# Gate/up pieces 1, 3 and 5 of a batch in the bank of the weighted values

## The chip, the cores and the metric

The kernel runs on one core of a Trainium2 chip. The metric is the device time of one execution in microseconds, the median of several runs. A core has TensorE (matrix products, which write to eight banks of PSUM), VectorE, ScalarE and GpSimd, and a queue of DMA transfers issued by SyncE. Each engine works through its own list of instructions in order, and they wait for one another by semaphores.

## What is computed

A transformer block with 16 batches of 256 tokens and 256 features: modulated layer norm, attention with 16 heads of 16, and a second layer norm with a feed-forward part of 8 experts (256 to 512 to 256), weighted per token by a top-p router.

```python
h = _layernorm(x, axis=-1) * (1 + ca) + sa
x = x + ga * attention(h, w_qkv, b_qkv, w_o, b_o)
h = _layernorm(x, axis=-1) * (1 + cb) + sb
# experts:
for e in range(8):
    g = silu(x @ gate_w[e].T)
    u = x @ up_w[e].T
    out = out + (g * u @ down_w[e].T) * w[:, e:e+1]
x = x + gb * out
```

## The kernel before

Products that need float32 precision are made of three float16 matmuls (high by high, high by low, low by high), hence the pairs of tiles with _h and _l.

The kernel has two stages. **Stage one** goes through the batches, one iteration per batch c, and does in one iteration parts of four batches: layer norm and q, k, v of the next one (n = c + 1), scores, exponentials and weighted values of c itself, the output projection, second layer norm and router of the last one (o = c - 1), and the first two experts, called early, of the one before it (a = c - 2). Iterations -3 to 3 and 14 to 17 are written out, and 4 to 13 are a loop of two iterations each, an even and an odd one. **Stage two** does the other six experts over blocks of 512 tokens.

The early experts' gate and up products of a batch are eight **pieces** (0 to 3 of expert 0, 4 to 7 of expert 1). Each piece is 12 matmuls of 256 columns: six for gate into the left half of a bank, six for up into the right half. For each piece ScalarE takes the tanh (th_e, tanh_piece, L547), VectorE makes from it sg_e (L855) and hf_e (L860, gated_piece), both of which read the bank, ScalarE copies hf_e to float16 (hid_eh, L554) and GpSimd makes the low half (hid_el, L451). The semaphore hfe_ready counts the finished hf_e, and gate_up_piece waits for it before it writes the bank again. early_down then makes the down products.

The eight PSUM banks in stage one: 0 to 3 hold scores and transposed scores of a pair of heads (even pairs in 0 and 1, odd ones in 2 and 3; L1154 and L1173); 4 holds the weighted values of two groups of heads (weighted_values, L1190), which VectorE turns into tq by a transpose (turned, L896, semaphore tq_ready); 5 holds the early pieces; 6 holds layer norm 1's transpose, k, v, output projection and router; 7 holds q, the maxima's transpose, layer norm 2's transpose and early_down.

VectorE's maxima of a pair of heads (mx, L886) read the banks of the scores. scores(c, pair) waits for the maxima of the pair two before it, whose banks it writes. TensorE's order in an iteration, as far as it matters here: piece 0, the transposes of layer norm 1 (L1200), scores of pairs 2 and 3, piece 1, scores 4, q (q_or_k(0), which waits for hl, the low half of h made by GpSimd, L459), piece 2, scores 5, k, piece 3, scores 6, v, scores 7, piece 4, output projection, the maxima's transpose (L1262), piece 5, early_down(0), transposed scores 0 and 1, piece 6, transposed scores 2, weighted values 0, transposed scores 3 and 4, piece 7, transposed scores 5, weighted values 1, and so on. VectorE's order around the start: hf_e of piece 0, rp (L819), maxima 2, rec (L915), at (L920, two products), aT (L925), sg_e and hf_e of piece 1, maxima 3 and 4, piece 2's sg_e and hf_e, maxima 5, route_order (L825 to L828), piece 3's sg_e and hf_e.

Of the kernel before, what the change touches and what calls it, by code (L numbers as in the profile page):

```python
# [53 lines left out]
CHUNKS = EARLY * IJ  # L54
# [22 lines left out]
def wait(engine, sem, value):  # L77

    if isinstance(value, int) and value <= 0:
        return  # L80
    engine.wait_ge(sem, value)


def adaln_block(nc, x, wqkv_t, bqkv_p, wo_t, b_o, router_t, gate_t, up_t, down_t, c_t, wmod, out):
    with ExitStack() as ctx:
# [3 lines left out]
        def sem(name):  # L89
            return ctx.enter_context(nc.semaphore(name))  # L90
# [142 lines left out]
        s = {n: sem(n) for n in names}  # L233
# [9 lines left out]

        def early_bank(c, i):

            return 5 if c.real or i % 2 == 0 else 0

        def down_bank(c, e):

# [265 lines left out]
        def _(act):  # L515
# [26 lines left out]
            def tanh_piece(c, a, i):  # L542

                if a.real:
                    wait(act, s["gue_done"], CHUNKS * a.n + i + 1)
                    wait(act, s["sge_ready"], CHUNKS * a.n + i)
                    act.activation(th_e[:, :], bank[:, early_bank(c, i), 0:S], ACT.Tanh, scale=0.5 / GU_SCALE).then_inc(s["the_ready"], 1)  # L547
# [158 lines left out]
        def _(dve):  # L706
# [142 lines left out]
            def gated_piece(c, a, i):  # L849

                if a.real:
                    wait(dve, s["the_ready"], CHUNKS * a.n + i + 1)

                    wait(dve, s["hfe_ready"], CHUNKS * a.n + i)
                    dve.scalar_tensor_tensor(out=sg_e[:, :], in0=th_e[:, :], scalar=1.0, in1=bank[:, early_bank(c, i), 0:S],  # L855
                                             op0=ALU.add, op1=ALU.mult).then_inc(s["sge_ready"], 1)
                    wait(dve, s["sge_ready"], CHUNKS * a.n + i + 1)

                    wait(dve, s["hidel_ready"], CHUNKS * a.n + i - 1)
                    dve.scalar_tensor_tensor(out=hf_e[:, i % 2, :], in0=sg_e[:, :], scalar=0.5 / GU_SCALE ** 2,  # L860
                                             in1=bank[:, early_bank(c, i), S:2 * S], op0=ALU.mult, op1=ALU.mult).then_inc(s["hfe_ready"], 1)
# [188 lines left out]
        def _(pe):  # L1050
# [34 lines left out]
            def product(dst, weights, moving, pieces):  # L1085

                terms = [pair for k in range(pieces) for pair in passes(*weights(k), *moving(k))]
                for i, (w, a) in enumerate(terms):
                    mm = pe.matmul(dst, w, a, start=(i == 0), stop=(i == len(terms) - 1))  # L1089
                return mm  # L1090

            def iteration(c):
                n, o, a = c.at(1), c.at(-1), c.at(-2)

                def gate_up_piece(i):

                    if a.real:
                        e, j = i // IJ, i % IJ
                        wait(pe, s["wgu_l"], i + 1)
                        if i == 0:  # L1100
                            wait(pe, s["h2h_ready"], a.n + 1)
                            wait(pe, s["h2l_ready"], a.n + 1)


                        spare = early_bank(c, i) != 5
                        wait(pe, s["hfe_ready"], CHUNKS * a.n + i - (0 if c.real or i == 0 else 1))
                        if spare:
                            wait(pe, s["exp_done"], PAIRS * B)
                        elif i == 0 and not o.real:

                            wait(pe, s["acc_ready"], CLEARED + TT * EARLY * a.n)
                        tokens = bass.ds(S * a.n, S)
                        for g in range(2):
                            mm = product(bank[:, early_bank(c, i), g * S:(g + 1) * S],
                                         lambda k: (gu_h[:, e, j, (g * KD + k) * P:(g * KD + k + 1) * P],
                                                    gu_l[:, e, j, (g * KD + k) * P:(g * KD + k + 1) * P]),
                                         lambda k: (h2h[:, k, tokens], h2l[:, k, tokens]), KD)
                        mm.then_inc(s["gue_done"], 1)
# [59 lines left out]
                def weighted_values(group):  # L1178

                    if not c.real:  # L1180
                        return
                    wait(pe, s["exp_done"], PAIRS * c.n + 2 * (group + 1))
                    if group == 0:
                        wait(pe, s["v_ready"], TT * (c.n + 1))
                    if group % 2 == 0:

                        wait(pe, s["tq_ready"], 2 * c.n + group // 2)
                    for t in range(TT):
                        for i in range(4):
                            mm = pe.matmul(bank[VW * i:VW * (i + 1), 4, (group % 2) * S:(group % 2 + 1) * S],  # L1190
                                           vx[:, c.par, t, 4 * group + i, :], prob[:, group % 2, i, t, :],
                                           start=(t == 0), stop=(t == TT - 1), skip_group_check=True,
                                           tile_position=(0, VW * i))
                    mm.then_inc(s["pv_done"], 1)
# [107 lines left out]


                gate_up_piece(0)
                ln1_transposed()
                scores(c, 2)
                scores(c, 3)
                gate_up_piece(1)
                scores(c, 4)
                q_or_k(0)  # L1310
                gate_up_piece(2)
                scores(c, 5)
                q_or_k(1)
# [22 lines left out]
                gate_up_piece(6)  # L1336
                scores_transposed(2)
                weighted_values(0)
                scores_transposed(3)
                scores_transposed(4)  # L1340
                gate_up_piece(7)
                scores_transposed(5)
                weighted_values(1)
                ln2_transposed()
                scores_transposed(6)
                weighted_values(2)
                scores_transposed(7)
                if isinstance(c.n, int) and c.n == -1:
# [89 lines left out]
```

## Time and profile before

| | |
|---|---|
| median of 3 runs | 1399.42 us (1399.05 to 1399.66) |
| profiled execution | 1399.36 us, of it span 1397.7 us |
| TensorE matmul busy | 1304.3 us, 93% |
| TensorE weight load busy | 830.1 us, 59% |
| VectorE busy | 999.4 us, 72% |
| ScalarE busy | 584.6 us, 42% |
| GpSimd busy | 276.9 us, 20% |

The span is the time between the first and the last instruction; the rest of the execution lies around it. Busy time of TensorE counts a matmul from its start to its modelled end, and matmuls overlap, so 93% is not TensorE at its peak: a matmul of 256 columns is listed with 0.27 us, but the next one starts 0.11 us after it. A row of the timeline names its start, its length, engine, line, the tiles and in brackets how long the engine had been idle and what ended this. L12 is line 12 of the kernel before. An iteration of the loop takes about 36 us, and batch c of stage one starts near 99 us for c = 2.

### The profile page before, as it was taken

How to read it: one execution, taken by the hardware profiler on the slowest of the kernel's cores; microseconds unless marked ns; L12 is line 12 of the kernel's file. 1: busy time of each engine (PE TensorE's matmuls, PEld its weight loads, DVE VectorE, ACT ScalarE, POOL GpSimd, SP SyncE). 2: the span in 40 equal slices, each digit the busy share in tenths (PEclk: the TensorE clock that was granted, in tenths of full speed). 3: DMA queues.
4: the chain of work that ended last, by engine and by line, in shares of the span. 5: the costliest groups of instructions: out<-in, count | busy, mean ns of one | idle time of the engine just before them, and what ended most of it. 6: DMA issues, size and time to landing. Idle time of an engine off the chain costs nothing.

```text
span 1397.7 us, 28409 instructions
## 1 busy us (share of the span) xinstructions
PE 1304.3 (93%) x10124; PEld 830.1 (59%) x10124; DVE 999.4 (72%) x1907; ACT 584.6 (42%) x1069; POOL 276.9 (20%) x325
## 2 busy tenths in 40 slices
PE   4779999999999999889999999999999999999997
PEld 3246666666666666565656665666566666666565
DVE  4478888888888888767666666766666676666677
ACT  3455555555555555434323332333333333333322
POOL 4134334444444433231000000000000000000332
PEclk9589999999999999999999999999999999999999
DMA  6422222222222223101000100000010002000222
GB/s 194 102 65 65 66 66 66 64 64 64 64 64 64 57 59 94 34 9 46 0 0 1 45 0 0 33 12 0 0 45 0 0 0 90 0 0 1 76 89 92
DMA packets 81519, 62.57 MB, mean 45 GB/s; under 512 B 7072, under 2 KB 75584, under 8 KB 81472
## 3 DMA queue, kind: packets, MB, share of 16 engines
q1 hardware_dynamic: 81472, 61.95, 16.9%
q8 instruction: 29, 0.48, 0.1%
q14 instruction: 18, 0.15, 0.0%
HBM read 44.99 MB, written 16.81 MB: 44 GB/s over the span
## 4 chain that ended last, share of the span: by engine, by line
PE 77%; DVE 12%; issue 5%; ACT 3%; DMA 1%; SPq 1%; POOL 0%; DVEq 0%; ACTq 0%
PE bank L1089 71%; PE bank L1190 3%; DVE sg_e L855 2%; PE bank L1154 2%; DVE mx L886 1%; DVE hf_e L860 1%; ACT prob L567 1%; DVE bn L780 1%; ACT th_e L547 1%; DVE at L920 1%; PE bank L1173 1%; DVE tq L896 1%; DVE acc L871 1%; DVE parts L787 1%; DVE parts L784 1%
## 5 line engine op out<-in xcount | busy, mean ns | idle before, releaser
L1089 PE MATMUL bank<-h2h,gu_h 128*128 (+2 forms) x1280 | 431.5, 337 | 31.0 <-DVE hf_e L860 27.3
L1089 PE MATMUL bank<-h2h,gu_l 128*128 (+2 forms) x1280 | 430.6, 336 | 0.0
L1089 PE MATMUL bank<-h2l,gu_h 128*128 (+2 forms) x1280 | 430.6, 336 | 0.0
L1020 DVE SCALAR_TENSOR_TENSOR prob<-prob,bank 128x512 f32<-128x512 f32 x192 | 131.4, 684 | 113.8 <-ACT prob L689 113.8
L1089 PE MATMUL bank<-dn_h,qst 128*128 128x256 f16 x768 | 209.3, 273 | 0.9 <-issue 0.9
L1089 PE MATMUL bank<-dn_h,kst 128*128 128x256 f16 x768 | 209.3, 273 | 0.0
L1089 PE MATMUL bank<-dn_l,qst 128*128 128x256 f16 x768 | 209.3, 273 | 0.0
L1089 PEld LDWEIGHTS bank<-h2h,gu_h 128*128 128x128 f16 x1280 | 124.9, 98 | 138.6 <-issue 30.6
L689 ACT ACTIVATE prob<-bank 128x512 f32<-128x512 f32 x192 | 113.5, 591 | 196.2 <-PE bank L1089 195.7
L1089 PEld LDWEIGHTS bank<-h2h,gu_l 128*128 128x128 f16 x1280 | 125.2, 98 | 96.4
L1089 PEld LDWEIGHTS bank<-h2l,gu_h 128*128 128x128 f16 x1280 | 125.3, 98 | 79.6
L886 DVE TENSOR_REDUCE mx<-bank 128x4 f32<-128x1024 f32 x128 | 152.7, 1215 | 12.5 <-PE bank L1154 12.4
L503 POOL TENSOR_TENSOR vx<-acc,at 128x512 f32<-128x512 f32 x14 | 17.8, 1294 | 718.7 <-DVE acc L1011 718.7
L567 ACT ACTIVATE prob<-bank 128x1024 f32<-128x1024 f32 x128 | 127.3, 1024 | 32.9 <-PE bank L1173 32.9
L691 ACT ACTIVATE qst<-q 128x512 f16<-128x512 f32 x96 | 60.4, 629 | 157.7 <-DVE q L1023 157.7
L691 ACT ACTIVATE qst<-hT 128x512 f16<-128x512 f32 x96 | 60.4, 629 | 147.9 <-DVE hT L1023 147.9
L1026 DVE TENSOR_TENSOR kst<-hT,qst 128x512 f16<-128x512 f32 x96 | 74.5, 776 | 66.8 <-ACT qst L691 66.8
L1026 DVE TENSOR_TENSOR kst<-q,qst 128x512 f16<-128x512 f32 x96 | 66.5, 693 | 66.8 <-ACT qst L691 66.8
L451 POOL TENSOR_TENSOR hid_el<-hf_e,hid_eh 128x256 f16<-128x256 f32 x128 | 88.6, 692 | 126.4 <-ACT hid_eh L554 126.4
L1089 PEld LDWEIGHTS bank<-dn_h,qst 128*128 128x128 f16 x768 | 75.1, 98 | 24.9 <-issue 1.2
L554 ACT ACTIVATE hid_eh<-hf_e 128x256 f16<-128x256 f32 x128 | 52.9, 413 | 88.2 <-DVE hf_e L860 87.6
L1089 PEld LDWEIGHTS bank<-dn_l,qst 128*128 128x128 f16 x768 | 75.1, 98 | 23.7
(140 smaller groups left out, 1991.4 us busy)
## 6 DMA issues: line engine op xcount, KB each, us to landing
qst<-q_scratch SPq DMA_DIRECT2D x96, 64.0 KB, 3.0
kst<-k_scratch SPq DMA_DIRECT2D x96, 64.0 KB, 3.1
xa<-in_x SPq DMA_DIRECT2D x16, 256.0 KB, 3.8
staged<-in_gate_t SPq DMA_DIRECT2D x8, 512.0 KB, 3.7
staged<-in_up_t SPq DMA_DIRECT2D x8, 512.0 KB, 4.6
staged<-in_down_t SPq DMA_DIRECT2D x8, 512.0 KB, 5.6
xr<-in_x SPq DMA_DIRECT2D x16, 256.0 KB, 2.7
residual<-xr SPq DMA_DIRECT2D x16, 256.0 KB, 3.2
```

Source lines behind the costliest of these rows:

```text
L451: pool.tensor_tensor(hid_el[:, i // IJ, i % IJ, :], hf_e[:, i % 2, :], hid_eh[:, i // IJ, i % IJ, :], ALU.subtract).then_inc(s["hidel_read ...
L554: act.activation(hid_eh[:, i // IJ, i % IJ, :], hf_e[:, i % 2, :], ACT.Copy).then_inc(s["hideh_ready"], 1)
L567: act.activation(prob[:, pair // 2 % 2, r:r + 2, :, :].rearrange("p a b c -> p (a b c)"), bank[:, r:r + 2, :].rearrange("p a b -> p (a b)" ...
L689: act.activation(th[j % 2], bank[:, 2 * (j % 2), :], ACT.Tanh, scale=0.5 / GU_SCALE).then_inc(s["th_ready"], 1)
L691: act.activation(hid_h[:, par, j, :], hf[j % 2], ACT.Copy).then_inc(s["hidh_ready"], 1)
L855: dve.scalar_tensor_tensor(out=sg_e[:, :], in0=th_e[:, :], scalar=1.0, in1=bank[:, early_bank(c, i), 0:S], op0=ALU.add, op1=ALU.mult).then ...
L886: dve.tensor_reduce(mx[:, :, :, pair].rearrange("p t o -> p o t"), bank[:, r:r + 2, :].rearrange("p o (t s) -> p o t s", t=TT), AX.X, ALU. ...
L1020: dve.scalar_tensor_tensor(out=sg[j % 2], in0=th[j % 2], scalar=1.0, in1=bank[:, 2 * (j % 2), :], op0=ALU.add, op1=ALU.mult).then_inc(s["s ...
L1026: dve.tensor_tensor(hid_l[:, par, j, :], hf[j % 2], hid_h[:, par, j, :], ALU.subtract).then_inc(s["hidl_ready"], 1)
L1089: mm = pe.matmul(dst, w, a, start=(i == 0), stop=(i == len(terms) - 1))
L1154: mm = pe.matmul(bank[:, 2 * (pair % 2) + odd, t * S:(t + 1) * S], qst[rows, c.par, pair, t * P:(t + 1) * P], kst[rows, c.par, pair, :], s ...
L1190: mm = pe.matmul(bank[VW * i:VW * (i + 1), 4, (group % 2) * S:(group % 2 + 1) * S], vx[:, c.par, t, 4 * group + i, :], prob[:, group % 2, ...
```

## The change

A bank is chosen per piece by early_bank. While an iteration has attention to do (c is real, 0 to 15), pieces 1, 3 and 5 now go to bank 4 and the others stay in bank 5. Outside it (iterations 16 and 17) nothing changes. The waits follow the banks: piece 1 waits for the last transpose of bank 4 of the batch ahead (tq_ready) instead of hf_e of piece 0; pieces 2 to 6 wait for one hf_e fewer, that is for the one of the piece before the last; piece 7 waits as before, since 6 and 7 are both in bank 5. The weighted values of group 0, which write bank 4 after piece 5, wait in addition for six hf_e. The order of instructions on all engines is the same.

```diff
         def early_bank(c, i):
 
-            return 5 if c.real or i % 2 == 0 else 0
+            if c.real:
+                return 4 if i in (1, 3, 5) else 5
+            return 5 if i % 2 == 0 else 0
...
-                        spare = early_bank(c, i) != 5
-                        wait(pe, s["hfe_ready"], CHUNKS * a.n + i - (0 if c.real or i == 0 else 1))
+                        spare = not c.real and early_bank(c, i) != 5
+                        if c.real and i == 1:
+                            wait(pe, s["tq_ready"], 2 * c.n)
+                        else:
+                            wait(pe, s["hfe_ready"], CHUNKS * a.n + i - (1 if 0 < i < 7 or not c.real and i > 0 else 0))
...
                     if group % 2 == 0:
 
                         wait(pe, s["tq_ready"], 2 * c.n + group // 2)
+                    if group == 0 and a.real:
+                        wait(pe, s["hfe_ready"], CHUNKS * a.n + 6)
```

TensorE's list at the start of weighted_values(0), loop's odd iteration, before (32x256 is one head's weighted values):

```order
L1173 MATMUL bank<-qst,kst 128x256 [waits exp_done]
L1173 MATMUL bank<-qst,kst 128x256 x3
L1190 MATMUL bank<-prob,vx 32x256 [waits tq_ready,v_ready,exp_done]
L1190 MATMUL bank<-prob,vx 32x256 x7
L1173 MATMUL bank<-qst,kst 128x256 [waits exp_done]
```

The same place now:

```order
L1178 MATMUL bank<-qst,kst 128x256 [waits exp_done]
L1178 MATMUL bank<-qst,kst 128x256 x3
L81 REGISTER_ALU [waits tq_ready,v_ready,exp_done]
L1197 MATMUL bank<-prob,vx 32x256 [waits hfe_ready]
L1197 MATMUL bank<-prob,vx 32x256 x7
```

Nothing has moved; the wait for hfe_ready is new and brings a register operation of its own ahead of the matmul.

## Rows read from the trace of the kernel before

**Rows 1.** Busy time by stretch: length, busy us (count) per engine, clock, DMA.
```profile
core 0: us, PE busy (x) PEld busy (x) DVE busy (x) ACT busy (x) POOL busy (x), PEclk, DMA share, GB/s
55.00:91.00 36.00, 26.05 (x206) 11.54 (x202) 22.54 (x38) 18.30 (x27) 8.06 (x9) 0.64 0.45 111
199.00:235.00 36.00, 33.06 (x345) 22.87 (x345) 30.45 (x69) 20.39 (x41) 14.31 (x18) 1.00 0.29 64
```

**Rows 2.** Waits of TensorE, 130 to 490: us in total, times, longest.
```profile
PE bank L1089 <- DVE hf_e L860: 16.5, 29, 1.2
```

**Rows 3.** Timeline of TensorE, odd batch c = 5, and c = 7's piece 2.
```profile
start us, us, engine line op out<-in xcount [idle before <-releaser]
208.84 0.28 PE L1089 MATMUL bank<-h2h,gu_h 128*128 x1 [0.50 <-DVE hf_e L860]
...
210.05 0.27 PE L1089 MATMUL bank<-h2h,gu_l 128*128 x1
210.25 0.39 PE L1154 MATMUL bank<-kst,qst 48*128 48x256 f16 x4
211.34 0.28 PE L1089 MATMUL bank<-hh,wq_h 128*128 128x256 f16 x1 [0.69 <-POOL hl L459]
...
213.55 0.28 PE L1089 MATMUL bank<-h2h,gu_h 128*128 x1 [0.73 <-DVE hf_e L860]
...
214.96 0.39 PE L1154 MATMUL bank<-kst,qst 48*128 48x256 f16 x4
...
229.54 1.07 PE L1190 MATMUL bank<-prob,vx 128*32 128x256 f32 x16 [0.15 <-ACT prob L567]
...
231.66 0.28 PE L1089 MATMUL bank<-h2h,gu_h 128*128 x1 [0.50 <-DVE hf_e L860]
...
285.63 0.28 PE L1089 MATMUL bank<-h2h,gu_h 128*128 x1 [0.72 <-DVE hf_e L860]
```

**Rows 4.** Timeline of VectorE in the same odd batch.
```profile
210.30 1.69 DVE L920 TENSOR_TENSOR at<-tq,rec 128x256 f32<-128x256 f32 x2
...
213.07 0.42 DVE L860 SCALAR_TENSOR_TENSOR hf_e<-sg_e,bank 128x256 f32<-128x256 f32 x1
213.41 2.35 DVE L886 TENSOR_REDUCE mx<-bank 128x4 f32<-128x1024 f32 x2
...
218.92 0.42 DVE L855 SCALAR_TENSOR_TENSOR sg_e<-th_e,bank 128x256 f32<-128x256 f32 x1 [0.59 <-ACT th_e L547]
```

**Rows 5.** The chain that ended last: start, us, what; between these TensorE alone.
```profile
213.55 1.48 PE bank L1089 x12
...
223.17 1.33 PE bank L1089 x12
```

**Rows 6.** Timeline: scores 5 and maxima 3, even batch 6, then c = 2.
```profile
249.51 1.22 DVE L886 TENSOR_REDUCE mx<-bank 128x4 f32<-128x1024 f32 x1
...
251.07 0.39 PE L1154 MATMUL bank<-kst,qst 48*128 48x256 f16 x4
...
106.35 1.22 DVE L886 TENSOR_REDUCE mx<-bank 128x4 f32<-128x1024 f32 x1
...
107.98 0.39 PE L1154 MATMUL bank<-kst,qst 48*128 48x256 f16 x4
```

**Rows 7.** Timeline early in the run: a reduction, and scores that waited for it.
```profile
68.41 1.23 DVE L886 TENSOR_REDUCE mx<-bank 128x4 f32<-128x1024 f32 x1 [0.27 <-PE bank L1154]
...
69.69 0.61 PE L1154 MATMUL bank<-kst,qst 48*128 48x256 f16 x4 [0.89 <-DVE mx L886]
```

**Rows 8.** Timeline of batch c = 15, VectorE and TensorE.
```profile
569.50 0.76 DVE L920 TENSOR_TENSOR at<-tq,rec 128x256 f32<-128x256 f32 x2
...
571.69 2.35 DVE L886 TENSOR_REDUCE mx<-bank 128x4 f32<-128x1024 f32 x2
...
573.32 0.39 PE L1154 MATMUL bank<-kst,qst 48*128 48x256 f16 x4
...
576.89 0.42 DVE L855 SCALAR_TENSOR_TENSOR sg_e<-th_e,bank 128x256 f32<-128x256 f32 x1 [0.32 <-ACT th_e L547]
```

## The prediction

> **What bounds the kernel now.** I read the table of busy time by stretches first. In a steady stretch of stage one TensorE is busy 33.06 us of 36.00 and VectorE 30.45 us, at a granted clock of 1.00 [rows 1]: two engines are near full, and neither is the bound alone. So the question is which of them ends each wait. The table of waits says that between 130 and 490 us TensorE waited 29 times for hf_e, 16.5 us in all [rows 2]. The change aims at this row: an early piece may not be written before VectorE has finished hf_e of the piece ahead, since all eight share bank 5.
>
> Then the timeline of TensorE in one odd batch of the loop (c = 5) [rows 3]. Three gaps wait for hf_e: 0.50 us ahead of piece 1 (208.84), 0.73 us ahead of piece 2 (213.55), 0.50 us ahead of piece 7 (231.66). The reader should see what stands right behind each. Piece 1 is followed by scores of pair 4 (210.25) and then by 0.69 us of waiting for hl (211.34). Piece 2 is followed by scores of pair 5 (214.96), and from 213.55 the chain that ended last runs on TensorE alone, to piece 5 at 223.17 and 1.33 us on [rows 5]; after it come the tanh and the gating of piece 5. That piece 2 starts late is therefore paid in full by the batch, and what starts earlier than 213.55 is not.
>
> **The change part by part.**
> *Piece 1* waits for the transpose of bank 4 of the batch ahead instead of hf_e of piece 0. That transpose is ahead of piece 0's gating on VectorE, so the wait is met and the 0.50 us goes. But pair 4's scores wait for the maxima of pair 2, and q for hl at 211.34, whose makers (ScalarE's copy, GpSimd's subtraction) take nothing from piece 1. The 0.50 us becomes waiting at q. Worth to the batch: 0.
>
> *Piece 2* now goes to bank 5 with only piece 0's hf_e needed. It starts when q's 12 matmuls are issued: 211.34 + 12 x 0.11 = 212.7 instead of 213.55, and its 12 matmuls are issued by 214.1. What is late next is pair 5's scores: they overwrite the banks that the maxima of pair 3 read, and that reduction starts at 213.41, right behind hf_e of piece 1 (213.07 to 213.49) [rows 4]. One such reduction takes 1.22 us [rows 6], so it ends at 214.63. TensorE's answer to a finished reduction can be read once where nothing else hid it: the reduction ended at 68.41 + 1.23 = 69.64 and scores started at 69.69 [rows 7], 0.05 us. So pair 5's scores start at 214.68 instead of 214.96: **0.28 us**. The same in an even batch: 249.51 + 1.22 + 0.05 = 250.78 instead of 251.07, 0.29 us; in the unrolled batch c = 2: 106.35 + 1.22 + 0.05 = 107.62 instead of 107.98, 0.36 us [rows 6].
>
> *Does the 0.28 us reach the end of the batch?* All behind pair 5's scores runs without a TensorE wait up to piece 5 [rows 5], so each is 0.28 us earlier if nobody else gets late. The nearest other engine is VectorE ahead of piece 3's gating: the gating starts at 218.92 after 0.59 us of waiting for the tanh, so VectorE is free at 218.33 [rows 4]. That tanh stands in ScalarE's row behind the copies of k, which TensorE releases, so it moves with TensorE; 0.59 us of cover are enough for 0.28. Behind it VectorE waits again for tanh of piece 5, and TensorE for hf_e of piece 6 (0.50 us at 231.66, unchanged: pieces 6 and 7 stay together in bank 5); these are the same chain, moved as a whole.
>
> *Pieces 3, 4, 5 and 6* start in the odd batch with no wait for hf_e (the chain runs through them [rows 5]; piece 6 comes after), so their weaker waits are worth 0 before, and only keep TensorE free once it runs 0.28 us earlier.
>
> *The added wait* in weighted_values(0) for six hf_e (piece 5) stands ahead of the exponentials' consumers: the weighted values of group 0, then pair 3 and 4 of the transposed scores, then piece 7. Piece 5's gating is over well before: it follows 224.52, the tanh behind the chain's 223.17 + 1.33, and the weighted values start at 229.54. It costs no waiting. It does add a register operation in the loop's odd batches. No row shows that one alone; between nothing and the 0.15 us that TensorE waits there now [rows 3] I take 0.1. Piece 7 waits 0.50 us behind it, so it is hidden; without that cover it would cost 5 x 0.1 = 0.5 us.
>
> *The last batch with attention*, c = 15, has no q, k, v to fill TensorE. Pair 5's scores: 571.69 + 1.22 + 0.05 = 572.96 instead of 573.32, 0.36 us; later the idle 0.32 us of VectorE ahead of piece 3's gating (576.89) goes as well, as piece 3 no longer waits for piece 2's hf_e. From there VectorE's row holds the pace [rows 8]. These are the same time seen at two places, not two gains: 0.3 at least, and 0.9 if piece 5's earlier start counted too. I take 0.4.
>
> **Sum.** 5 x 0.28 + 5 x 0.29 (loop) + 3 x 0.36 (c = 2, 3, 14) + 0.4 (c = 15) = 1.40 + 1.45 + 1.08 + 0.40 = 4.3 us. Batches 0 and 1 have no early pieces, 16 and 17 keep their waits, stage two is only moved. The profiled execution took 1399.36 us (span 1397.7 and 1.66 outside), so 1395.0; the median of before is 0.06 higher: **1395.1 us**. Bounds: the answer to the reduction could be as slow as 0.20 us, the distance from piece 1's last matmul to pair 4's scores that is seen where weights of another height are loaded (210.05 to 210.25 [rows 3]). Then a batch of the loop gains 0.13, the sum is 10 x 0.13 + 3 x 0.21 + 0.3 = 2.2 us and the time 1397.2. Upwards, 0.05 more per batch and 0.9 in the last: 5.5 us, 1393.9.
>
> **A rule weighed.** What the rows show is that the gap ahead of piece 2 is 0.73 us, and that the reduction which pair 5's scores need ends 1.08 us after that gap's end. The Trainium skill ("Perfetto Trace Analysis", Optimizing Tensor Performance) says that independent matmul groups should go round several PSUM banks, so that reading one out lies beside the next group's matmuls. By that rule, which this change follows, the whole waits at pieces 1 and 2 would be saved.
>
> **The rivals.**
> (a) *Full release.* If TensorE set the pace by itself, a batch would gain 0.50 + 0.73 = 1.23 us, 14 batches 17 us: 1382. Against it: pair 4's and pair 5's scores wait for VectorE, which works without a gap from hf_e of piece 1 (213.07) through the reductions to 218.33. Chance 0.04. The rule named above would give this time.
> (b) *The next wait takes most of it.* VectorE's own pace up to the maxima of pair 3 is untouched. If pair 5's scores answer late (0.13 us a batch, above), or VectorE's or GpSimd's operations stretch by 0.1 us as they now lie beside others, 2 us stay: 1397.4, within 0.2%. Such stretching is in the trace: VectorE's two products at<-tq,rec took 1.69 us in batch 5, where GpSimd's subtraction of hl lies beside them [rows 4], and 0.76 us in batch 15, which has no hl [rows 8]. For it: ScalarE's tanh of piece 1 and TensorE's piece 2 get new neighbours. Against it: nothing of GpSimd's is moved ahead of the maxima of pair 3. Chance 0.15.
> (c) *Slower: the clock falls.* TensorE's idle time is put elsewhere: now one gap of about 1.0 us ahead of q and one of 0.6 us ahead of pair 5's scores. In the stretch from 55 to 91 us the granted clock was 0.64, that is partly at the level of 1.2 GHz instead of 2.4, with TensorE busy 26.05 of 36 us [rows 1]. One fall over the run of matmuls from 213.55 to 224.50 [rows 5] would make 11 us into 22 at half the clock: 1395.1 + 11 = 1406. It decides from about 7 us of such matmuls on. Against it: TensorE's idle time in sum shrinks, and with gaps of 0.69 and 0.73 us so close together the clock is 1.00 today. Chance 0.05.
> (d) *The change doesn't do it.* If the transpose of bank 4 were late, piece 1 would wait for it, and piece 2 behind it: 1399.4. That transpose is done before piece 0 gives its first tanh. Chance 0.02.
>
> **How the numbers follow.** The forecast has 0.74. A measurement of this kernel can tell 0.2%, 2.8 us, from no change, so the line lies at 1396.6. The forecast's own case and (a) are on the faster side: 0.78; (b) and (d) within: 0.17; (c) slower: 0.05. The range runs from 1393.6 to 1398.0: it takes in the bounds 1393.9 and 1397.2 and the middle of (b), and leaves out (a), (c) and (d), 0.11, and the far part of (b).
>
> **What would show it.** In the profile after: no gap for hf_e ahead of pieces 1 and 2; piece 2 about 0.9 us earlier than now after hl; a new wait of about 0.6 us, pair 5's scores for mx; the wait for hl grown to about 1 us; 0.50 us ahead of piece 7 as before; ScalarE's k and VectorE's piece 3 nearer by 0.28, that is VectorE's wait for that tanh 0.3 instead of 0.59; and two batches of the loop, from piece 2 to piece 2, 71.5 us instead of 285.63 - 213.55 = 72.08 [rows 3]. The forecast is wrong if pair 5's scores don't follow the maxima of pair 3 by 0.05 us, if VectorE's reductions grow, or if the clock of a stage-one stretch is under 1.00.

## Result: 1391.43 us, 8.1 us less, and the profile after

| | before | after |
|---|---|---|
| median, 6 runs each | 1399.54 us | 1391.43 us |
| lowest to highest | 1398.86 to 1401.34 | 1390.97 to 1395.24 |
| ratio | 1 | 0.9947 (0.9932 to 0.9962) |
| span of the profiled execution | 1397.7 us | 1389.3 us |

The forecast was 1395.1 us with a range from 1393.6 to 1398.0. The time lies below the range, and the gain is nearly double the forecast one. The ratio is that of the means; by the means the gain is 7.4 us.

The timeline of TensorE after, in the same odd batch c = 5 as [rows 3] (start, us, engine, line, operation, tiles, count, in brackets the idle time before and what ended it):

```profile
202.80 0.28 PE L1091 MATMUL bank<-h2h,gu_h 128*128 x1
...
204.60 0.39 PE L1159 MATMUL bank<-kst,qst 48*128 48x256 f16 x4 [0.31 <-DVE mx L888]
205.87 0.28 PE L1091 MATMUL bank<-hh,wq_h 128*128 128x256 f16 x1 [0.88 <-POOL hl L461]
...
207.19 0.27 PE L1091 MATMUL bank<-h2h,gu_h 128*128 x1
...
209.21 0.39 PE L1159 MATMUL bank<-kst,qst 48*128 48x256 f16 x4 [0.55 <-DVE mx L888]
...
225.89 0.28 PE L1091 MATMUL bank<-h2h,gu_h 128*128 x1 [0.43 <-DVE hf_e L862]
```

And VectorE beside it, which answers to [rows 4]:

```profile
207.59 0.42 DVE L862 SCALAR_TENSOR_TENSOR hf_e<-sg_e,bank 128x256 f32<-128x256 f32 x1
207.93 2.35 DVE L888 TENSOR_REDUCE mx<-bank 128x4 f32<-128x1024 f32 x2
...
213.16 0.42 DVE L857 SCALAR_TENSOR_TENSOR sg_e<-th_e,bank 128x256 f32<-128x256 f32 x1 [0.31 <-ACT th_e L549]
```

The gaps ahead of pieces 1 (202.80) and 2 (207.19) are gone. Two waits for mx stand in their place, 0.31 us for pair 4's scores and 0.55 us for pair 5's, and the wait for hl has grown to 0.88 us. The reduction that pair 5's scores need ends at 207.93 + 1.22 = 209.15, and they start 0.06 us later. VectorE's wait ahead of piece 3's gating has fallen from 0.59 to 0.31 us, by 0.28.

The waits of TensorE between 126 and 482 us, the answer to [rows 2]:

```profile
PE bank L1091 <- POOL hl L461: 9.7, 10, 1.2
PE bank L1159 <- DVE mx L888: 8.3, 20, 0.9
PE bank L1091 <- DVE hf_e L862: 4.0, 9, 0.5
```

Of the 16.5 us for hf_e, 4.0 are left, those ahead of piece 7. But 8.3 us of waiting for mx are new and 2 us for hl have been added: most of what was taken away came back under another name.

**Where the 8.4 us of span are.** The operation rec of VectorE (L915, now L917) runs once per batch, so its starts mark the batches. The first of these rows is before, the second after, both batch c = 2, the first batch that has any early piece:

```profile
102.91 0.34 DVE L915 RECIPROCAL rec<-tq 128x32 f32<-128x32 f32 x1
```

```profile
98.77 0.34 DVE L917 RECIPROCAL rec<-tq 128x32 f32<-128x32 f32 x1
```

At this mark the changed kernel is already 4.1 us ahead, and at the mark of batch c = 1, ahead of every piece, 4.0 us (65.59 against 69.55): in a part of the program whose instructions and waits are the same in both. From mark c = 2 to mark c = 15 it takes 461.78 instead of 466.21 us, 4.4 us less; from c = 15 to 16, 32.02 instead of 31.80; from there to the end 796.7 us in both. So the gain is in two places, and only the second was forecast. The busy time by stretches of the changed kernel, then of the one before (length, busy us and count of TensorE, its weight loads, VectorE, ScalarE and GpSimd, granted clock, share of DMA, GB/s), shows what differs in the first:

```profile
56.00:64.00 8.00, 5.64 (x76) 2.50 (x76) 3.85 (x6) 4.95 (x6) 0.00 (x0) 1.00 0.83 200
64.00:72.00 8.00, 5.63 (x40) 3.21 (x40) 7.68 (x10) 3.55 (x8) 2.21 (x2) 0.79 0.27 91
```

```profile
56.00:64.00 8.00, 6.53 (x54) 2.11 (x50) 1.69 (x4) 4.66 (x5) 0.00 (x0) 0.50 0.92 185
64.00:72.00 8.00, 6.23 (x42) 2.67 (x43) 6.23 (x8) 1.90 (x4) 1.15 (x1) 0.50 0.33 113
```

Before, TensorE ran at 1.2 GHz through the whole of 56 to 72 us; after, it had 2.4 GHz from 56 to 64.

### The profile page after: what moved, and what is told of

The parts are those of the page before. It is cut to its first block, busy times and chain, and to the rows that moved or that the text cites. A ratio compares the mean times of both kernels' runs of the same rounds, so it can differ in the third digit from the quotient of the medians.

```text
span 1389.3 us, 28418 instructions
## 1 busy us (share of the span) xinstructions
PE 1298.4 (93%) x10124; PEld 832.3 (60%) x10124; DVE 998.9 (72%) x1907; ACT 582.9 (42%) x1069; POOL 276.7 (20%) x325
## 4 chain that ended last, share of the span: by engine, by line
PE 76%; DVE 13%; issue 5%; ACT 3%; DMA 2%; SPq 1%; DVEq 0%; POOL 0%; ACTq 0%
PE bank L1091 69%; PE bank L1197 3%; DVE mx L888 3%; DVE sg_e L857 2%; PE bank L1159 2%; ACT prob L569 1%; ACT th_e L549 1%; DVE bn L782 1%; DVE at L922 1%; DVE hf_e L862 1%; PE bank L1178 1%; DVE tq L898 1%; DMA qst<-nm 1%; DVE acc L873 1%; DVE parts L789 1%
```

## The experiments

"Two iterations" below is the time from a mark to the next but one in the loop (72.08 us before, 71.5 after), worked out from the starts of rec.

### Is the start chance?

Both kernels were run again, unchanged.

> The kernel before, unchanged, to see how much its own executions differ at the start. Theory A (a chance state at the start): the filling iterations up to batch 2 run partly at 1.2 GHz, and how much of them differs from execution to execution whatever the kernel; then some executions have the short start that the changed kernel's trace shows (about 4 us less, mean clock 0.987 instead of 0.982) and come near 1395.3, others stay at 1399.4. Theory B (the start belongs to the change): all executions of this kernel are at 1399 to 1401 and none is near 1395. A loop iteration takes 36.04 us in both.

> The changed kernel, unchanged, beside the kernel before on the same chip. Theory A: executions fall into two groups, near 1391.2 with a mean clock of 0.987 and near 1395 with 0.982; the steady part differs from before by 10 x 0.29 + 3 x 0.36 + 0.4 = 4.4 us in either, and the rest is the start. Theory B: all are near 1391. A loop iteration takes 35.75 us in both.

Measured: the kernel before again 1399.1 us (1396.58 to 1402.57, 11 runs) beside 1399.31 (29 runs); the changed one 1393.33 (1390.88 to 1396.43, 6 runs), ratio 0.9956 (0.9941 to 0.9972). The profiled execution of the kernel before reached mark c = 2 at 99.10 us this time, at 102.91 the first time, with this stretch:

```profile
56.00:64.00 8.00, 5.83 (x80) 2.44 (x76) 3.34 (x6) 4.95 (x6) 0.00 (x0) 0.99 0.90 193
```

The changed kernel's reached the mark at 103.17 this time and at 98.77 before, and had this in the same stretch:

```profile
56.00:64.00 8.00, 6.63 (x56) 2.38 (x60) 2.56 (x4) 4.12 (x5) 0.00 (x0) 0.50 0.97 218
```

So both kernels have the short and the long start, and in these four traces the short one has a clock of 0.99 or 1.00 in this stretch and the long one 0.50. Theory A stands for the size: four microseconds of the start belong to no program. The steady part, c = 2 to 15, is 466.15 against 462.07 us.

> The changed kernel, unchanged, again beside the kernel before, for the spread of its start. Theory A (chance): over this and the earlier runs the share of executions with the short start (mean clock 0.984 or more) is the same in both kernels, about one in four, and within each kind of start the two kernels differ by 4.4 to 5.5 us. Theory B: the changed kernel has the short start more often, as so far (7 of 12 against 11 of 63).

> The changed kernel again, for the share of executions with the short start. Chance: near the share of the kernel before in the same rounds, and over all runs it falls to a third or less. A property of the change: again near one half.

> As the run before it: chance gives near the share of the kernel before, a property of the change gives one half. The mean difference to before is 4.4 to 4.9 us for equal shares and 6 for the shares seen so far.

Measured: 1395.09 (10 runs, ratio 0.9962), 1394.58 (6, 0.9966) and 1394.65 us (6, 0.9959). Over all 34 runs of the changed kernel the median is 1394.7 us and the mean 5.6 us under the mean of the 83 runs of the kernel before (4.8 to 6.3 by resampling). Within the short starts the means differ by 5.4 us, within the long ones by 4.8. The first measurement's 8.1 us had four short starts of six against none of six. The short start was seen in 12 of 34 runs (up to 1392.1 us) of the changed kernel and 14 of 83 (up to 1397.6) of the kernel before; in the last two of these experiments it was 2 of 12, beside 1 of 11 of the kernel before in the same rounds. A kernel shown further down, with the changed kernel's banks and the old waits, had it in 2 of 12 runs. The share fell towards the other's, but whether it is the same stays open.

### The start taken out

```diff
+                def extra(count):
+                    for _ in range(count):
+                        pe.matmul(bank[:, 5, 0:S], wq_h[:, 0, 0:P], wq_h[:, 0, 0:S], start=True, stop=True)
...
+                    filling = isinstance(c.n, int) and c.n < 2
+                    if filling:
+                        if c.n == 0 and pair == 0:
+                            wait(pe, s["gr_ready"], 1)
+                        extra(50 if c.n == 0 and pair == 0 else 4)
...
+                    if isinstance(c.n, int) and c.n < 2:
+                        extra(24 if pair == 0 else 4)
```

> The kernel before with extra matmuls that nobody reads (into bank 5, 50 ahead of the first scores, 4 ahead of every scores and transposed scores of batches 0 and 1, 24 ahead of the wait for nm), so that TensorE does not stand still in the filling iterations. Theory A (the start's length hangs on TensorE's clock there, and falls by chance): the clock stays near 2.4 GHz up to batch 2, the executions lie closer together than the 6 us of before, and the time falls to 1390 to 1396. Rival: the start waits for transfers and VectorE and the extra work only adds, 1400 to 1410. The loop iteration stays at 36.04.

> The changed kernel with the same extra matmuls. Theory A: with the start's chance taken out, the difference to the kernel before with the extra matmuls is the steady part alone, 4.4 us (4.0 to 4.8). Theory B (the change also shortens the start): the difference is 6 to 8 us.

Measured: 1393.9 us (1392.75 to 1394.18) for the kernel before with the extra matmuls, 1389.05 (1387.88 to 1389.57) for the changed one. The spread of six runs is 1.4 and 1.7 us instead of some 6, and the difference of the means is 4.8 us (4.2 to 5.4). From the stretches of the changed kernel with the extra matmuls, for the two above:

```profile
56.00:64.00 8.00, 7.68 (x88) 3.81 (x80) 4.78 (x7) 3.64 (x5) 0.00 (x0) 1.00 0.97 229
64.00:72.00 8.00, 6.75 (x63) 4.52 (x61) 7.53 (x9) 3.82 (x8) 2.48 (x3) 1.00 0.20 60
```

Matmuls whose result nobody reads make the kernel before 5.5 us faster: TensorE no longer drops to 1.2 GHz while it waits for transfers and VectorE. The kernel before with them has a clock of 1.00 from 56 to 64 us too, reaches mark c = 2 at 97.48 and takes 466.11 us from there to c = 15, as without them. The Trainium skill ("TensorE: Matmul & The Clock Gate", Part 1) says that the clock is granted by how busy the array has lately been; the stretch from 56 to 64 us agrees, with 0.50 in the long start and 1.00 with the extra matmuls.

Theory A's 4.4 us lie within the interval, theory B's 6 to 8 do not. So 4.8 us is the best figure for the change itself. The two profiled executions differ by 5.3 us: 4.25 between c = 2 and c = 15, 0.1 from there to 16, and 1.0 ahead of mark c = 2 (97.48 against 96.47), which no run took apart.

### Which of the moves is it?

```diff
-                return 4 if i in (1, 3, 5) else 5
+                return 4 if i == 1 else 5
...
-                            wait(pe, s["hfe_ready"], CHUNKS * a.n + i - (1 if 0 < i < 7 or not c.real and i > 0 else 0))
+                            wait(pe, s["hfe_ready"], CHUNKS * a.n + i - (1 if i == 2 or not c.real and i > 0 else 0))
```

> Only piece 1 goes to bank 4; pieces 3 and 5 stay in bank 5 with their old waits. Theory A (the gain of the steady part is the wait ahead of piece 2, bounded by the maxima of pair 3): piece 2 starts without waiting, pair 5's scores wait for mx about 0.5 us, a loop iteration takes 35.75 to 35.9 us; up to 0.15 of the 0.29 may be lost as piece 3 now has to wait for hf_e of piece 2 (which ended 0.06 us ahead of it before). Rival (all three moves work together): 36.0, no gain from one alone.

Measured: 1399.83 us, ratio 1.0007 (0.9997 to 1.0018); two iterations 72.02 us, so 0.03 of the 0.29 us an iteration are left. I had expected up to half of it to go, and nearly all went. TensorE's timeline says why:

```profile
213.36 0.39 PE L1159 MATMUL bank<-kst,qst 48*128 48x256 f16 x4 [0.55 <-DVE mx L888]
...
215.33 0.28 PE L1091 MATMUL bank<-h2h,gu_h 128*128 x1 [0.15 <-DVE hf_e L862]
```

Pair 5's scores start early as in the changed kernel, but piece 3 now waits for piece 2's hf_e (214.85 + 0.42 = 215.27), which follows the maxima of pair 4 on VectorE and has not moved. In the kernel before this wait was hidden by less than 0.1 us. Whether piece 3's freed wait is worth anything without piece 1's, the next kernel shows.

```diff
-                return 4 if i in (1, 3, 5) else 5
+                return 4 if i in (3, 5) else 5
...
-                        if c.real and i == 1:
-                            wait(pe, s["tq_ready"], 2 * c.n)
-                        else:
-                            wait(pe, s["hfe_ready"], CHUNKS * a.n + i - (1 if 0 < i < 7 or not c.real and i > 0 else 0))
+                        wait(pe, s["hfe_ready"], CHUNKS * a.n + i - (1 if 3 <= i < 7 or not c.real and i > 0 else 0))
```

> Only pieces 3 and 5 go to bank 4, piece 1 stays in bank 5 and piece 2 keeps its wait for hf_e of piece 1. Theory: nothing in the loop had to wait for hf_e ahead of pieces 3 to 6, so a loop iteration stays at 36.04. Rival (the second bank helps by itself wherever it is used): 35.9 or less.

Measured: 1399.4 us (one run), two iterations 72.08, as expected. The freed waits of pieces 3 to 6 are worth nothing in the loop by themselves; the gain needs piece 1's move and the freed wait ahead of piece 3 together.

```diff
-                        if c.real and i == 1:
-                            wait(pe, s["tq_ready"], 2 * c.n)
-                        else:
-                            wait(pe, s["hfe_ready"], CHUNKS * a.n + i - (1 if 0 < i < 7 or not c.real and i > 0 else 0))
+                        wait(pe, s["hfe_ready"], CHUNKS * a.n + i - (0 if c.real or i == 0 else 1))
```

> Pieces 1, 3 and 5 go to bank 4 as in the changed kernel, with all the old waits for hf_e kept. Theory A (the loop's gain comes from the waits and not from the place): 36.04 us per loop iteration, or 0.01 more for the added wait, and 1399.4 if the start is the long one, 1395.3 if it is the short one. Rival (reading one bank while TensorE writes another one costs or saves something): an iteration other than 36.04. If the start's length goes with the program's text and not with chance, this kernel tells whether the banks are what does it.

Measured: 1399.19 us, ratio 0.9997 (0.9989 to 1.0006), two iterations 72.07. The place of the pieces costs and saves nothing; the waits do it. This kernel has the added wait of the weighted values as well, and its price can be read in the even batch c = 6:

```profile
265.95 1.07 PE L1194 MATMUL bank<-prob,vx 128*32 128x256 f32 x16 [0.34 <-ACT prob L569]
267.88 0.28 PE L1091 MATMUL bank<-h2h,gu_h 128*128 x1 [0.32 <-DVE hf_e L862]
```

The kernel before has 0.23 and 0.43 us at these two places: 0.1 us more ahead of the weighted values, 0.1 less ahead of piece 7, hidden. In the odd batches of this kernel nothing is added there (0.15 us as before), while in the changed kernel it is the odd ones that have 0.08 more (0.23) and the even ones nothing. What decides this is not known.

### Is the maxima of pair 3 the new bound?

```diff
-                                      bank[:, r:r + 2, :].rearrange("p o (t s) -> p o t s", t=TT),
+                                      bank[:, r:r + 2, :].rearrange("p o (t s) -> p o t s", t=TT)[:, :, :, 0:S // 2 if pair == 3 else S],
```

> The kernel before with the maxima of pair 3 taken over half of the tokens only (the row maxima of that pair are then of half the keys), which takes some 0.5 us from VectorE at the place where the changed kernel's pair-5 scores wait. Theory: in the kernel before these scores stand behind piece 2 and piece 2 behind hf_e of piece 1, which comes ahead of that reduction, so nothing is gained: 36.04 us per loop iteration. Rival (VectorE's load sets the pace in both): 35.5.

> The changed kernel with the same halved reduction. Theory: the new wait of pair 5's scores for mx goes, they start 0.2 us after piece 2's last matmul, about 0.46 to 0.55 us earlier, and a loop iteration takes 35.25 us as long as VectorE's and ScalarE's work ahead of piece 3's gating leaves room (0.3 us of wait were left there, and the shorter reduction gives 0.5 more). Rival (something else holds at the same time as mx): 35.6 or more.

Measured (one run each): 1400.9 and 1403.79 us; two iterations 72.07 and 72.90. In the kernel before the shorter reduction gains nothing, as expected. In the changed kernel the wait for mx ahead of pair 5's scores was gone, and yet the iteration became 0.7 us longer instead of 0.5 shorter: my theory fell here. The rival's number (35.6 or more) was met, but another wait that merely held the pace would have left the iteration at 35.75, not made it longer. VectorE's rows, and GpSimd's beside them:

```profile
255.53 0.28 DVE L827 TENSOR_TENSOR ties<-rp 128x128 f32<-128x128 f32 x1
255.73 1.25 DVE L828 TENSOR_TENSOR before<-rp 128x128 f32<-128x128 f32 x1
256.90 0.76 DVE L830 TENSOR_TENSOR ties<-ties,earlier 128x128 f32<-128x128 f32 x1
```

```profile
255.55 1.27 POOL L470 TENSOR_TENSOR kl<-k,kh 128x512 f16<-128x512 f32 x1 [1.02 <-ACT kh L620]
256.79 0.71 POOL L453 TENSOR_TENSOR hid_el<-hf_e,hid_eh 128x256 f16<-128x256 f32 x1
```

A product of 0.28 us took 1.25, from 255.73 to 256.98, and ended 0.16 us after the GpSimd subtraction beside it (255.55 + 1.27 = 256.82). The next one, of 0.28 us elsewhere, took 0.76 and ended 0.16 us after the subtraction beside it. With scores 5 earlier, k and so kl came earlier, and ran into route_order. The Trainium skill ("SBUF — State Buffer", Who interferes with whom) says that a VectorE instruction with two inputs in SBUF contends with a GpSimd instruction that reads SBUF, and that a reduction never does. The rows agree: the two products are stretched, while the two reductions at 213.41 in [rows 4] take 2.35 us as everywhere, with GpSimd's hid_el beside them from 214.02 on. The next kernel tests it by moving route_order out of the way.

```diff
-                maxima(c, 5)
                 route(route_order)
+                maxima(c, 5)
```

> The changed kernel with the maxima of pair 3 over half of the keys as before, and route_order ahead of the maxima of pair 5 instead of behind them. Theory (the loss of the halved reduction came from route_order's float32 products, which met GpSimd's kl and took 1.25 and 0.76 instead of 0.28 us): they are back at 0.28 us each, and a loop iteration takes 35.2 to 35.5 instead of 36.45. Rival (the earlier scores themselves cost it): it stays above 36.

Measured (one run): 1386.69 us; two iterations 70.43 us, 35.2 each.

```profile
249.16 0.28 DVE L828 TENSOR_TENSOR before<-rp 128x128 f32<-128x128 f32 x1
```

The products are back at 0.28 us, GpSimd's kl starts 0.5 us after the last of them has ended (250.11), and pair 5's scores have no wait for mx. One exchange of VectorE's list turned a loss of 0.7 us an iteration into a gain of 0.5. Both halves of the theory stand now: the maxima of pair 3 were the bound in the changed kernel, and GpSimd beside route_order is what an earlier kl costs. The exchange with the maxima left whole was not run; in the changed kernel's loop route_order's products take 0.28 us each, so it had no collision there to remove.

### A version that beats both

```diff
                 route(route_probabilities)
                 maxima(c, 2)
+                gated_piece(c, a, 1)
+                maxima(c, 3)
+                route(route_order)
                 if o.real:
...
-                gated_piece(c, a, 1)
-                maxima(c, 3)
-                maxima(c, 4)
                 gated_piece(c, a, 2)
+                maxima(c, 4)
                 maxima(c, 5)
-                route(route_order)
                 gated_piece(c, a, 3)
```

> The changed kernel with the extra matmuls of the filling iterations, and with VectorE's list in another order: hf_e of piece 1 and the maxima of pair 3 ahead of rec, at and aT, route_order right behind them, piece 2's gating ahead of the maxima of pairs 4 and 5. Theory: the new wait of pair 5's scores for mx goes (the maxima are ready before piece 2 is), the products at<-tq,rec no longer lie beside GpSimd's hl and hid_el (0.8 instead of 1.7 us), route_order no longer ends beside GpSimd's kl; a loop iteration takes 35.1 to 35.3 us instead of 35.75, and the whole 1381 to 1384. Rival (VectorE or ScalarE turns up late for another wait at once): 35.6 or more.

> The changed kernel with VectorE's list in the new order, without the extra matmuls: a loop iteration of 35.17 us as with them, and 1381.3 plus what the start loses, some 5 us more: 1384 to 1388.

> The kernel before (all pieces in bank 5) with VectorE's list in the new order and no extra matmuls. Theory: hf_e of piece 1 is now ready 2.5 us earlier, so the wait ahead of piece 2 goes without a second bank; the wait ahead of piece 1 stays but is hidden as it was. Most of the gain of the order comes here too: a loop iteration of 35.3 us or less. Rival (two pieces in work are needed for it): 35.7 or more.

All three compute everything.

| kernel | time, us | ratio to before | two iterations, us |
|---|---|---|---|
| changed, new order, extra matmuls | 1381.34 (1379.25 to 1381.67) | 0.9872 (0.9853 to 0.9890) | 70.34 |
| changed, new order | 1386.47 (1381.32 to 1386.76) | 0.9905 (0.9891 to 0.9920) | 70.4 |
| before, new order | 1392.45 (1391.22 to 1393.33) | 0.9949 (0.9935 to 0.9964) | 70.66 |

From VectorE in the first of them, the answer to the row 210.30 of [rows 4]:

```profile
307.86 0.28 DVE L828 TENSOR_TENSOR before<-rp 128x128 f32<-128x128 f32 x1
...
308.63 0.76 DVE L925 TENSOR_TENSOR at<-tq,rec 128x256 f32<-128x256 f32 x2
```

The two products take 0.76 us where GpSimd is idle, instead of 1.69 beside it. The order alone, with one bank, gives 0.71 us an iteration in the loop, more than twice what the second bank gave; on top of it the bank is worth 0.13 to 0.16 more in the loop. With one bank piece 3 still waits 0.16 us there for piece 2's hf_e (at 213.14). Outside the loop the bank is worth more: the kernels differ by 6 us in all, of which the loop explains some 1.5. In the profiled executions c = 2 and 3 together take 71.83 us with one bank and 67.82 with two, and c = 14 takes 35.52 and 33.20; one piece of batch 2 waits 1.68 us for hf_e with one bank. No experiment took the written-out batches apart.

## Why the prediction missed

*The start.* The step that failed is the one which says "Batches 0 and 1 have no early pieces" and sets the sum against the profiled execution's own time. It took the filling iterations as a fixed quantity, that is, it put their difference between two executions at nothing. In the first comparison it was 4.1 us of the 8.4 us of span. Their clock of 0.64 stood in [rows 1] and was used only for a rival that makes the kernel slower. The marks showed 4 us of difference there from one execution to the next, and the times of the kernel before went from 1396.3 to 1402.6 us in 83 runs, where three runs within 0.6 us had been shown. A range for a single comparison had to take these 4 us in on both sides. The chance for faster, 0.78, went the right way, but that the first comparison came out so far beyond the forecast was luck of the starts, as far as the runs show: over all runs the means differ by 5.6 us, and with the start taken out by 4.8.

*Piece 1* was right in its worth: nothing from it reaches the batch. Its 0.50 us turned into 0.31 us of waiting for mx ahead of pair 4's scores, which the prediction didn't name, and 0.19 more for hl.

*Piece 2* was right, at 0.28 to 0.29 us: the two iterations of the loop fell from 72.08 to 71.5 us, and pair 5's scores follow the reduction by 0.06 us. The bound of 0.13 us per batch was not needed. For c = 2 to 15 the sum had 1.40 + 1.45 + 1.08 = 3.9 us; four traces with all the old waits show 466.1 to 466.3 and six with the new ones 461.8 to 462.3, so 3.8 to 4.5. The loop gave 2.9 of it as forecast; c = 2 and 3 gave 0.6 to 1.2 instead of 0.72.

*The last batch*: 0.4 us forecast, at most 0.1 found. Where the clock stays at 1.00, c = 15 takes 31.80 us before and 31.70 to 32.02 after. Mechanism (b) was there: piece 3 was early, and with it ScalarE's ah and GpSimd's al, which met route_order in every trace of the changed kernel:

```profile
567.72 1.24 DVE L830 TENSOR_TENSOR ties<-ties,earlier 128x128 f32<-128x128 f32 x1
```

```profile
567.56 1.24 POOL L474 TENSOR_TENSOR al<-aT,ah 128x512 f16<-128x512 f32 x1
```

The product took 1.24 instead of 0.28 us. Batch 15 had *rival (c)*, a fall of the clock, too, in some executions of either kernel. The repeated kernel before took 32.95 us there instead of 31.80: after an idle time of 1.99 us the 12 matmuls of piece 2 started 0.21 us apart instead of 0.11, at a granted clock of 0.51 from 568 to 571 us.

```profile
568.04 0.37 PE L1089 MATMUL bank<-h2h,gu_h 128*128 128x256 f16 x1 [1.99 <-DVE hf_e L860]
568.21 0.42 PE L1089 MATMUL bank<-h2l,gu_h 128*128 128x256 f16 x1
568.42 0.42 PE L1089 MATMUL bank<-h2h,gu_l 128*128 128x256 f16 x1
```

In the first trace of the kernel before the same idle time of 1.99 us left the clock at 1.00. The repeated changed kernel had a clock of 0.50 from 571 to 577 us and took 32.54.

*Pieces 3 to 6*: that piece 3's weaker wait only "keeps TensorE free" was right in the changed kernel, but its weight was not seen. Without it 0.26 of the 0.29 us are lost.

*The added wait*: about 0.1 us and hidden, as taken.

*The cover behind scores 5*: the prediction named 0.59 us of VectorE's wait and called it enough. It was, but there was a nearer limit that no wait shows: kl came 0.3 us earlier, to the end of route_order, and 0.5 us more made it collide. *Rival (a)*, the rule of rotating banks, would have given 17 us; the waits went as the rule says, and the time didn't, since VectorE's reductions ended next.

## What to carry to other kernels

Before a sum is set against a trace, look at how much the unchanged stretches differ between executions. Here the stretches with a clock under 1.00 in the filling phase were what varied, and filling them with matmuls that nobody reads was worth more than the change. A wait that is freed is worth, at most, the distance to the next thing that ends last on the waited-for engine, not its own length. And when an engine gets earlier, look at which products of VectorE its followers on GpSimd will now lie beside.

## What the runs showed of the hardware

Extra matmuls of no use in the fill kept TensorE's clock at 1.00 in the stretches from 56 to 72 us and took 5.5 us off. A float32 product of VectorE of 0.28 us took up to 1.25 us beside a GpSimd subtraction, and two products of 0.76 us in all took 1.69, while reductions out of PSUM held their 1.22 us beside GpSimd. A clock fall in one piece of batch 15 (0.51 from 568 to 571 us) cost one execution of the kernel before 1.15 us, and after the same idle time of 1.99 us it didn't fall in another.
